# Reordering GpSimd's last sends, the last product, the roots and the last router at the end of a state-space stage

## The edit

On GpSimd, in the last iteration, the mask (`router_member`) and the shift of the router of block `p` come ahead of the last product; the six remaining sends of block `BLOCKS - 3` come ahead of the four roots, with the router's steps between the first of them; the first four sends of block `p` stand between the roots, the other four behind the iotas; and the last block's router steps follow without sends between them. On TensorE the ranks of block `p` come in front of the last two parts of the last sum. On VectorE the first `own_low` moves behind the last normalization.

```diff
@@ TensorE, end() @@
-                    for k in range(4 * STATE):
+                    for k in range(4 * STATE - 2):
                         if SUM_AT[k] >= 4 * STATE:
                             sum_states(r, k)
                     ranks()
+                    for k in range(4 * STATE - 2, 4 * STATE):
+                        sum_states(r, k)
                     turn_group(0)
                     turn_group(1)
@@ VectorE, end() @@
                     norm_group(0)
-                    own_low(0)
                     add_group(2)
                     norm_group(1)
                     add_group(3)
                     norm_group(2)
                     norm_group(3)
+                    own_low(0)
                     own_low(1)
                     router_pick(r)
                     router_rank(r)
@@ GpSimd, end() @@
-                    times_c(STEPS - 1, 1)
                     router_member()
                     router_shift()
-                    for m in range(2, 4):
+                    times_c(STEPS - 1, 1)
+                    router_den()
+                    send_rows(BLOCKS - 3, 2)
+                    router_spread()
+                    send_rows(BLOCKS - 3, 3)
+                    router_weigh()
+                    for m in range(4, TT * TOPK):
                         send_rows(BLOCKS - 3, m)
-                    router_den()
-                    router_spread()
-                    router_weigh()
                     for j in range(TT):
-                        send_rows(BLOCKS - 3, 4 + j)
                         rstd_group(j)
+                        send_rows(p, j)
                     pool.wait_ge(sum_done, STEPS)
                     ...
-                    for m in range(4):
+                    for m in range(TT, TT * TOPK):
                         send_rows(p, m)
                     router_member(r)
                     router_shift(r)
-                    send_rows(p, 4)
                     router_den(r)
-                    send_rows(p, 5)
                     router_spread(r)
                     router_weigh(r)
-                    for m in range(6, TT * TOPK):
-                        send_rows(p, m)
                     for m in range(TT * TOPK):
                         send_rows(r, m)
```

## The program it belongs to

```python
def step(h, inp):                       # the state-space recurrence, 16 states for each of 512 channels
    xt, dt_t, B_t, C_t = inp
    A_disc = jnp.exp(A[None, None, :] * dt_t[:, :, None])
    h = A_disc * h + dt_t[:, :, None] * B_t[:, None, :] * xt[:, :, None]
    y_t = jnp.einsum('bed,bd->be', h, C_t) + D * xt
    return (h, y_t)
...
y = jax.nn.silu(y + res)
return y @ W_out.T
...
router_probs = jax.nn.softmax(jnp.einsum('bnc,ec->bne', x, router_w), axis=-1)
expert_weights, expert_idx = jax.lax.top_k(router_probs, TOP_K)
expert_weights = expert_weights / (expert_weights.sum(axis=-1, keepdims=True) + 1e-09)
h = jax.nn.gelu(jnp.einsum('bnc,efc->bnef', x, expert_w1) + expert_b1, approximate=False)
out_all = jnp.einsum('bnef,ecf->bnec', h, expert_w2) + expert_b2
out_k = jnp.take_along_axis(out_all, expert_idx[..., None], axis=2)
return (out_k * expert_weights[..., None]).sum(axis=2)
...
x = _layernorm(x + mamba(x)); x = _layernorm(x + experts(x))
```

## Where the time went without the edit

| what | us |
|---|---|
| time, median of 3 runs (lowest to highest) | 1483.7 (1483.37 to 1484.91) |
| time of the profiled execution | 1482.52 |
| its span in the trace | 1480.8 |
| PE busy | 1319.2 (89%) |
| DVE busy | 1096.2 (74%) |
| POOL busy | 1066.9 (72%) |
| ACT busy | 1011.1 (68%) |
| last block's first matmul of `turn_group` | 905.73 |
| first load of rows for the expert stage, issued by POOL | 956.31 |
| first matmul of the expert stage | 960.36 |

### One profiled run, no edit

One profiled execution on the slowest core, in us unless ns is written; L12 is line 12 of the kernel. 1 busy time (PEld: TensorE's weight loads), 2 busy tenths in 40 slices (PEclk: granted clock), 3 DMA queues, 4 the chain that ended last, 5 costly groups with the idle time before them and its releaser, 6 DMA issues. The chain is left out here.

```text
span 1480.8 us, 29011 instructions
## 1 busy us (share of the span) xinstructions
PE 1319.2 (89%) x8844; PEld 1096.6 (74%) x8845; DVE 1096.2 (74%) x1839; ACT 1011.1 (68%) x1370; POOL 1066.9 (72%) x970
## 2 busy tenths in 40 slices
PE   4699899999899899899998996099999999999990
PEld 1367678678678677677787785089999999999980
DVE  5779989879989879889788894556566666656554
ACT  4898997997998998989989872233434343433334
POOL 3379888888988998979989997645555555555543
PEclk8699999999999999999999997599999999999995
DMA  7423132132232232232222336332664732622217
GB/s 266 139 65 100 61 107 74 62 101 70 85 118 71 77 112 76 82 118 70 89 88 76 97 97 221 125 74 40 170 153 102 203 92 40 170 39 43 32 22 231
DMA packets 96433, 150.25 MB, mean 101 GB/s; under 512 B 10867, under 2 KB 51443, under 8 KB 96341
## 3 DMA queue, kind: packets, MB, share of 16 engines
q1 hardware_dynamic: 74372, 116.52, 24.6%
q0 software_dynamic: 16704, 27.29, 9.3%
q10 hardware_dynamic: 5264, 5.26, 1.0%
HBM read 100.26 MB, written 48.78 MB: 101 GB/s over the span
## 5 line engine op out<-in xcount | busy, mean ns | idle before, releaser
L1336 POOL TENSOR_TENSOR arena<-arena 128x1024 f32<-128x1024 f32 x256 | 605.6, 2377 | 25.7 <-DVE arena L1035 14.8
L477 PEld LDWEIGHTS d_ps<-ident,arena 128*128 128x128 f32 x2048 | 240.5, 144 | 148.3 <-issue 70.1
L477 PE MATMUL d_ps<-ident,arena 128*128 128x128 f32 x2048 | 323.0, 282 | 29.5 <-DVE arena L1035 26.2
L1035 DVE TENSOR_TENSOR_SCAN arena<-arena,carry,d_ps 128x512 f32<-128x512 f32 x256 | 313.7, 1267 | 45.0 <-PE d_ps L477 44.8
L1035 DVE TENSOR_TENSOR_SCAN arena<-arena,d_ps 128x512 f32<-128x512 f32 x256 | 300.6, 1208 | 59.6 <-PE d_ps L477 58.2
L770 ACT ACTIVATE arena<-u_tok,b_tok 128x512 f32<-128x512 f32 x508 | 324.7, 712 | 18.1 <-PE d_ps L477 17.3
L490 PE MATMUL y_ps<-ident,arena 128*128 128x128 f32 x2048 | 298.0, 275 | 12.2 <-POOL arena L1336 12.2
L1682 ACT ACTIVATE h_t<-ht_ps 128x512 f32<-128x512 f32 x142 | 84.4, 594 | 288.4 <-PE ht_ps L1737 288.4
L788 ACT ACTIVATE arena<-dt,neg_a 128x2048 f32<-128x2048 f32 x128 | 255.4, 1995 | 2.1 <-DVE neg_a L1265 1.1
L490 PEld LDWEIGHTS y_ps<-ident,arena 128*128 128x128 f32 x2048 | 239.3, 142 | 13.9 <-POOL arena L1336 13.8
L1722 PE MATMUL h_ps<-arena,xg_t 128*128 x852 | 217.6, 404 | 0.6 <-issue 0.6
(11 more groups left out here) (221 smaller groups left out, 1595.1 us busy)
## 6 DMA issues: line engine op xcount, KB each, us to landing
arena<-c_rows SPq DMA_DIRECT2D x128, 256.0 KB, 3.3
arena<-weight_parts SPq DMA_DIRECT2D x20, 1024.0 KB, 6.0
weight_parts<-arena SPq DMA_DIRECT2D x64, 256.0 KB, 3.5
xg<-expert_rows POOLq DMA_DIRECT2D x71, 130.0 KB, 2.4
arena<-in_pieces SPq DMA_DIRECT2D x16, 512.0 KB, 7.6
arena<-in_pieces SPq DMA_DIRECT2D x64, 128.0 KB, 3.3
expert_out<-arena SPq DMA_DIRECT2D x1, 4224.0 KB, 14.9
weight_parts<-arena SPq DMA_DIRECT2D x4, 1024.0 KB, 5.0
```

The costliest lines, as they stand in the source:

```text
L477: last = nc.tensor.matmul(d_ps[:, c % 2, j * P:(j + 1) * P], ub[:, g % U_RING, j, c * P:(c + 1) * P], t.ident[:], start=True, stop=True, i ...
L1035: nc.vector.tensor_tensor_scan(h[:, g % H_RING, c, :], decay[:, g % D_RING, c, :], d_ps[:, c % 2, :], 0.0 if i % 2 == 0 else carry[:, n, c ...
L1336: nc.gpsimd.tensor_tensor(h[:, g % H_RING, lo:hi, :], h[:, g % H_RING, lo:hi, :], c_row[:, g % C_RING:g % C_RING + 1, :].broadcast_to([P, ...
```

## Expected

GpSimd's in-order list was taken to set the path to the expert stage. The last send, 6 us earlier including 1.3 at the mask, less 0.8 given back, made about 5.2 us: 1478.5 us, between 1475.8 and 1481.6.

## On the chip

Change in run time: -0.48%.

The changed kernel takes 1476.51 us (median of 13 runs, 1474.69 to 1481.95) against 1483.8 us for the kernel before (median of 13 runs, 1482.2 to 1488.61): a ratio of 0.9952 with a 95% interval of 0.9942 to 0.9962, or 5.6 to 8.6 us less. The profiled execution took 1477.34 us, its span 1475.6 us.

The account below looks back on a forecast made before the run.

Parts of the forecast that it names:

- 1.3 us up to the last mask: GpSimd, state-space stage's last product to last router's mask: mask at 927.7 instead of 929.01, a gain of 1.3 us.
- 3.4 from there to the last block's first send: GpSimd behind the last mask: 9.7 us shrink to about 6.3, putting the last block's first send at 934.0.
- 1.4 over the last eight sends: GpSimd, last block's sends: fewer run beside VectorE's subtractions, the last ending near 946.7 instead of 952.87.
- less 0.8: Expert stage's first loads, now overlapping VectorE's subtractions: 0.8 us of the gain given back.
- The sum of 27.2 us: GpSimd from 899.57 to the last mask: product, router steps, sends, roots and iotas added up, reaching about 926.8.
- 0.9 for the subtractions: GpSimd's sends beside VectorE's two early subtractions: last mask taken at 927.7 rather than about 926.8.
- three older sends no longer stand there: GpSimd between last mask and last block's first send: removing three older sends cuts 9.7 us to about 6.3.
- Two of the last eight sends beside the subtractions instead of four: GpSimd's last sends: about two, not four, take 1.97 us instead of 1.06 while VectorE subtracts.
- The ranks ahead of the last sum: TensorE, last router: early ranks only shorten its chain, which stays hidden behind GpSimd's sends.
- The way to slower, packed sends of 1.97 us each: GpSimd, ten sends ahead of last mask at 1.97 us, not 0.97: mask near 937.5, about 1489 us; slower 0.04.

## Review

### Why the prediction was right about the time, and where its steps missed

The main cause of the 7.3 us measured (1483.8 to 1476.5): GpSimd's list is what the expert stage waits for, and the change closes holes in it and takes part of it out from beside VectorE's subtractions. From the last unchanged instruction, a cast, to the first load of the expert stage the trace shows 60.16 us before and 53.52 after, 6.64 less, in two halves. The waits for VectorE were 1.74, 3.55, 0.32 and 1.70 us before and are 0.55, 0.30, 0.36 and 2.83 after: 7.3 against 4.0, so 3.3 us. The rest, about 3.4 us, is work that no longer runs beside subtractions: the last eight sends take 11.96 us instead of 14.13, and a root of 1.40 us and a cast of 1.21 take 0.57 and 0.18, against one send that now takes 1.48 instead of 0.96.

- **The direction and the size.** Forecast were 5.2 us less and 1478.5, with a range of 1475.8 to 1481.6; measured is 1476.51. The stage that was named, GpSimd's ordered list in front of the expert stage, is the one that sets the time: in five kernels that differ in that list and in what feeds it, the stretch from the cast to the first load and the median time go together. They are 60.2 us and 1483.8 (1484.73 in later runs) for the kernel before, 60.2 and 1483.1 with the mask, the shift and the ranks early alone, 57.1 and 1480.29 with four sends put back behind the last mask, 56.6 and 1479.93 with the order of the sends changed alone, 53.5 and 1476.51 for the changed kernel.
- **That the total came so near is in part luck**, since the steps missed in both directions. Forecast were 1.3 us up to the last mask, 3.4 from there to the last block's first send and 1.4 over the last eight sends, less 0.8; the trace shows 0.6, 3.7, 2.2 and nothing given back.
- **The last mask was forecast 1.3 us earlier and came 0.5 later in the trace**, 0.6 earlier if counted from the last unchanged instruction, whose own place differs by up to 1.4 us between executions. The sum of 27.2 us added only busy time with the sends' gaps, and 0.9 for the subtractions; it left out the waits that stay, 0.55, 0.30 and 0.36 us. That is the term that was too small.
- **The stretch from the mask to the last block's first send was forecast to shrink from 9.7 to about 6.3 us, and shrank to 6.0**, but the cause that was given, that three older sends no longer stand there, is the smaller part of what the first send gained. Four stood there, one of them inside a wait for VectorE that is there anyway (1.70 us with it, 2.83 without). Put back into their old places, with all else as changed, they brought the 9.73 us back to the hundredth, but the mask moved 2.5 us forward in return, until it waited 2.87 us for VectorE. So the first send came 1.2 us later than in the changed kernel, out of the 4.3 us that the whole change had moved it forward, and two more of the last eight sends fell beside the subtractions; the stretch to the first load gave back 3.6 of its 6.6 us. A send that is taken from one place of an ordered list is paid in another, unless the place has a wait to hide it in.
- **Two of the last eight sends beside the subtractions instead of four**: so it is in the trace (1.86 and 1.96 us), and that subtractions are the reason is shown by holding them back in the kernel before: all eight sends took 0.96 to 1.24 us, 10.22 us for all of them instead of 14.13. The eight were put at 12.7 us (934.0 to 946.7) and took 11.96, so this gain was forecast too small.
- **0.8 us was given back for the loads of the expert stage that now overlap the subtractions; they lost nothing.** The first two took 0.61 and 0.57 us, as they did before, when no subtraction ran, and the first matmul of the expert stage came 3.34 us behind the first load instead of 4.05. This step missed, and so did the sum by as much.
- **The ranks ahead of the last sum were called hidden, with no effect.** Early ranks, with the mask and the shift that stand in front of them, have none alone: 1483.1 us beside 1484.73 for the kernel before in the same runs, a ratio of 0.9993 (0.9983 to 1.0004). But without them the new order of the sends stretched the wait in front of the division to 4.17 us, and the first root came 3.1 us later. The sends that used to fill that wait had been moved away, so it had to be shortened at its source. The two parts together gain 6.6 us in the stretch, apart 3.6 and 0.
- **The way to slower, packed sends of 1.97 us each, did not come**: they took 0.96 to 1.20 us, but for one of 1.48 beside a subtraction. There were fourteen of them between the last product and the last mask, as in the forecast's own sum, and not the ten of this rival.

What stays open: the share of VectorE's first subtraction, which moved behind the last normalization. It was not moved alone; the 3.1 us of the early ranks are there at the first root, ahead of it, but what it would have cost in its old place beside the earlier roots was not run. Nor were the early mask and shift separated from the early ranks.

### What to carry to other kernels

In an engine's ordered list, what counts is where work that is ready stands against the waits: count the idle time in brackets on that engine first, move ready work into it, and then ask which wait the moved work used to hide. Price a move from all the places it touches, with what another engine runs beside it, since here half the gain came from instructions that took half as long or less elsewhere. Two parts of a change that are worth 3.6 and 0 us alone can be worth 6.6 together, so a part that does nothing by itself isn't yet useless.

### What the runs showed of the hardware

An indirect send of 128 rows took 0.96 us on GpSimd with VectorE idle, and 1.86 to 1.97 us beside VectorE's subtraction of two 128x1024 arrays; a root of one column went from 0.57 to 1.40 us and a cast of eight columns from 0.18 to 1.21 when one ran beside such a subtraction. Plain loads issued by the same engine beside such subtractions kept the 0.55 to 0.61 us that they took without, where the forecast had given back 0.8 us for them. The Trainium skill, in "SBUF — State Buffer", section "Who interferes with whom", says that a VectorE instruction with both inputs in SBUF contends with a GpSimd instruction that reads SBUF, and not with one that only writes it. For the sends, the root and the cast, whose rows name `pos`, `var` and `rk` as inputs, the traces agree, with the numbers above; what a plain load reads is shown by no run here.
